# Router ties inside the comparison, a gate read from one transposed weight, rope read from PSUM, and base rows on GpSimd

## The chip, the cores and the metric

One NeuronCore of a Trainium2 chip (core 0) runs one program from launch to its last store. The metric is the device time of that program in microseconds (us), median over runs; lower is better. TensorE multiplies (and transposes, as a multiplication with the identity), VectorE (DVE) does elementwise work and reductions, ScalarE (ACT) does activations and copies, GpSimd (POOL) does elementwise work and indirect DMAs, and the sync engine (SP) issues the other DMAs. Each engine takes its instructions in program order; they meet at semaphores.

## The reference, cut to what matters

Eight batches of 1024 tokens of 256 channels pass through a state-space mixer and then a feed-forward part in which only 127 tokens of a batch take part.

```python
h = _layernorm(x) * (1 + ca) + sa
x = x + ga * mixer(h)                 # projections, conv of 4 taps, b/c/dt, scan, group norm, gate, out
h = _layernorm(x) * (1 + cb) + sb     # x below is this h
weights = (h @ router_w)[..., 0] + router_b[0]
topv, topi = jax.lax.top_k(weights, 128)
sel_mask = weights > topv[:, -1]                  # the gate
sel_idx = sort(topi[:, :127])
x_sel, pos_sel, w_sel, m_sel = h, positions, weights and mask rows at sel_idx
q, k = rope(hn @ wq, pos_sel), rope(hn @ wk, pos_sel)   # hn = rmsnorm(x_sel); attention of 16 heads
x2 = x_sel + o + gelu(rmsnorm(x_sel + o) @ w1) @ w2
out = scatter(x2 * w_sel at sel_idx) + h * (1 - sel_mask)
x = x + gb * out
```

Every token thus gets a base row, `x + gb * (norm(x) * (1 + cb) + sb)`, and the 127 chosen ones are written over it.

## The kernel before

Everything is written out by hand: five instruction streams, about 180 semaphores, no scheduler. A batch `b` runs the mixer, and in the same instruction streams, piece by piece between the mixer's own steps, runs the feed-forward part of the batch before it, called `f = b - 1`. So batches 1 to 7 of the main loop each hold a mixer and a feed-forward part; batch 0 has only a mixer, and after the loop a tail runs the feed-forward part of batch 7 alone. The order on each engine is that of the code in its `batch(b, f)`.

A batch falls into these stages on TensorE: x and z projections (`x_proj`, `z_proj`, line 1815), the output projection of f (`out_`, 2020), the b and c projections by sums of quarters (`bc_product`, 1848) with the feed-forward steps of f in between, and the scan over 8 chunks of 128 tokens (`scan`). Places that matter here:

- **The rank.** `ffn_wrow` brings all 1024 router weights as a row to every partition (`wrow`, copied to the tile Eg by ScalarE). VectorE's `ffn_rank` compares each tile of 128 weights with the row: first eight equality products with a triangle of ones (`Pm`, line 1506), then for each tile a counting comparison (1513) and a comparison to which `Pm` is added (1515). TensorE's `ffn_rank` sums the result (2043) and waits for it (`G_ready`).
- **The gathered rows.** GpSimd's `gather` fetches the 127 rows, their mask rows and positions by indirect DMA. VectorE's `ffn_norm` makes `hn`; TensorE transposes it (`ffn_turn`, 2061) into PSUM bank `F_HNT`; ScalarE copies it.
- **Gate, angles, rope.** `ffn_gate` counts over the row how many weights reach a chosen token's weight (1557). `ffn_angles` makes the rope angles, `ffn_rope` copies q and k from PSUM to Eg (1604) and does four products (1614 to 1617) and a sum (1618) there. `dt_rows` (1285), `dt_cols` (1291) and `decay_steps` (1298 to 1304) are the mixer's own steps between them.
- **Scores and probabilities.** `ffn_scores` on VectorE takes four groups of heads: scale and mask (1634), row maximum (1639), its negative (1640); ScalarE's exponentials (1033) follow; `ffn_probs` divides (1647), and TensorE's `ffn_AT` (2125) transposes the result.
- **The base rows.** ScalarE's `second_norm` writes the normalised rows (881) into the tile hT (zs for f = 6, EC for f = 7) in two halves, late in the batch. VectorE's `base` does three operations of 128 x 512 for each of four pairs of row tiles: times the row `cg_`, plus the row `sg_` (both 1552), plus `xr` (1554). The two rows are folded by GpSimd (`fold_base_rows`, 744 and 745) after `F_AV`, the attention product. SP stores each pair (`base_stores`, 549) behind the mixer's carry transfers (`carries`, 558 and 567).
- **The start of the scan.** VectorE's `scan` begins with `masked(0)` (1359), `ffn_proc` (1675) and `weigh(0)` (1350); TensorE's second `turn_b` (1928) waits for `weigh(0)`. GpSimd multiplies the loaded carry factors (`carry_columns`, 707).

VectorE's order at this last place is:

```python
                    ffn_x1(f)
                    ffn_rest(f)
                bc_add(b, 1, 3, 1)
                for i, j in enumerate(BASE_ORDER):
                    base(f, j, i)
                scan(b, last)
```

## Time and profile before

| | |
|---|---|
| runs | 1394.89, 1397.89 and 1400.82 us, median 1397.89 |
| the profiled execution | 1396.7 us, of which the span from the first to the last instruction is 1395.0 |
| busy share of TensorE, VectorE, ScalarE, GpSimd | 93%, 75%, 49%, 34% |
| mean granted TensorE clock | 0.971 |
| period of one batch of the main loop (start of `x_proj` to the next) | 162.7 to 164.6 us |

Matmuls are pipelined, so a busy TensorE is not one at its peak. In the rows below a time is counted from the start of the span, a name left of `<-` is what an instruction writes, `xN` is how many instructions a row merges, and square brackets give the idle time before a row and what ended it.

### The profile page before, as it was taken

The page shows a single profiled execution, that of the slowest core. Times are in us where ns is not written, and L with a number is a line of the kernel's source. Part 1 is how long each engine was busy: PE and PEld are TensorE (multiplying, and loading weights), DVE is VectorE, ACT ScalarE, POOL GpSimd, SP SyncE. Part 2 cuts the span into 40 slices and gives each one's busy share as a digit, 9 for nine tenths or more (in the row PEclk, how much of TensorE's full clock was granted, in tenths as well). Part 3 has the DMA queues.
Part 4 walks back from the last instruction along what each step waited for, and adds up shares of the span by engine and source line. Part 5 has one row for each costly group of instructions (what it writes and reads, how often), then busy time and mean ns, then how long its engine had stood idle before and what let it go on. Part 6 is the DMA issues. An engine that isn't in the chain of part 4 may idle for free.

```text
span 1395.0 us, 28909 instructions
## 1 busy us (share of the span) xinstructions
PE 1292.6 (93%) x11278; PEld 984.0 (71%) x11285; DVE 1044.8 (75%) x2715; ACT 681.3 (49%) x1343; POOL 474.7 (34%) x523
## 2 busy tenths in 40 slices
PE   8999999899998999989998999989999896989985
PEld 4777678776877668776686767876778765867643
DVE  3637796878868787877968878687887879687672
ACT  4634445556274553735446553645537353463413
POOL 6217122541406323262224514163231621335130
PEclk9999999999999999999999999999999997999998
DMA  7014000430005100330004300051002300032010
GB/s 263 2 38 117 31 20 1 96 93 31 20 23 132 43 24 20 85 105 28 9 14 93 96 31 20 2 126 62 31 20 68 121 24 8 20 93 67 31 51 4
DMA packets 61783, 75.31 MB, mean 54 GB/s; under 512 B 8520, under 2 KB 48328, under 8 KB 61648
## 3 DMA queue, kind: packets, MB, share of 16 engines
q1 hardware_dynamic: 55632, 67.12, 16.8%
q0 software_dynamic: 6016, 6.35, 1.7%
q8 instruction: 90, 1.47, 0.4%
q14 instruction: 45, 0.37, 0.1%
HBM read 55.28 MB, written 18.11 MB: 53 GB/s over the span
## 4 chain that ended last, share of the span: by engine, by line
PE 66%; DVE 20%; issue 5%; ACT 5%; POOL 2%; DMA 1%; POOLq 0%; SPq 0%; DVEq 0%; ACTq 0%
PE ps L1848 17%; PE ps L1815 12%; PE ps L2020 8%; PE ps L1908 4%; DVE hT L1552 4%; PE ps L1956 3%; DVE EC L1513 2%; DVE Mt L1506 2%; PE ps L1898 2%; PE ps L1919 2%; PE ps L1971 2%; PE ps L1928 2%; PE ps L2125 2%; PE ps L2091 2%; ACT xT L901 1%
## 5 line engine op out<-in xcount | busy, mean ns | idle before, releaser
L1848 PE MATMUL ps<-hT,ws_s 128*128 128x256 f32 x896 | 212.8, 391 | 0.0
L1848 PEld LDWEIGHTS ps<-hT,ws_s 128*128 128x128 f32 x896 | 171.9, 195 | 23.6
L1253 DVE SCALAR_TENSOR_TENSOR xT<-xc,cols_s,xT 128x512 f32<-128x512 f32 x192 | 139.7, 774 | 2.4
L1848 PE MATMUL ps<-xT,wb_s 128*128 128x256 f32 x512 | 117.9, 384 | 3.3 <-ACT xT L908 3.2
L1815 PE MATMUL ps<-hT,wx_s 128*128 128x512 f32 x256 | 117.6, 603 | 0.0
L1815 PE MATMUL ps<-hT,wz_s 128*128 128x512 f32 x256 | 112.8, 593 | 0.1
L2020 PE MATMUL ps<-CT,xT 128*128 128x256 f32 x512 | 111.9, 379 | 0.9 <-DVE xT L1450 0.9
L1848 PEld LDWEIGHTS ps<-xT,wb_s 128*128 128x128 f32 x512 | 97.7, 193 | 20.6 <-issue 7.8
L2020 PEld LDWEIGHTS ps<-CT,xT 128*128 128x128 f32 x512 | 97.2, 190 | 17.8 <-issue 5.0
L1359 DVE TENSOR_TENSOR Mt<-ps,Eg 128x512 f32<-128x512 f32 x128 | 82.4, 684 | 34.1 <-PE ps L1956 31.5
L976 ACT ACTIVATE XB<-ps 128x512 f32<-128x512 f32 x64 | 38.3, 598 | 120.0 <-PE ps L1919 120.0
L965 ACT ACTIVATE Eg<-ps 128x512 f32<-128x512 f32 x128 | 69.4, 595 | 51.4 <-PE ps L1944 51.3
L707 POOL TENSOR_TENSOR EC<-EC,CT 128x512 f32<-128x512 f32 x64 | 91.8, 1459 | 0.6
L1815 PEld LDWEIGHTS ps<-hT,wz_s 128*128 128x128 f32 x256 | 47.9, 190 | 55.4 <-issue 54.2
L938 ACT ACTIVATE BT<-ps 128x512 f32<-128x512 f32 x64 | 38.0, 594 | 98.8 <-PE ps L1848 98.8
L1815 PEld LDWEIGHTS ps<-hT,wx_s 128*128 128x128 f32 x256 | 46.1, 190 | 50.4 <-issue 48.7
L756 POOL TENSOR_TENSOR rstdb<-rstdb,mhalf 128x2 f32<-128x2 f32 x32 | 25.6, 801 | 163.8 <-DVE rstdb L1486 163.8
L1956 PE MATMUL ps<-CT,BT 64*64 64x128 f32 x2048 | 73.6, 286 | 8.3 <-issue 7.3
L744 POOL TENSOR_TENSOR ftmp<-modrow 128x256 f32<-128x256 f32 x7 | 5.1, 726 | 207.5 <-PE ps L2138 207.5
L1956 PEld LDWEIGHTS ps<-CT,BT 64*64 64x64 f32 x2048 | 63.7, 143 | 16.7 <-issue 11.8
L1908 PE MATMUL ps<-Mt,XB 128*64 128x128 f32 x1024 | 73.0, 285 | 0.6 <-issue 0.6
L713 POOL TENSOR_TENSOR xT<-xT,cols_s 128x512 f32<-128x512 f32 x64 | 71.6, 1124 | 0.6
(327 smaller groups left out, 2838.1 us busy)
## 6 DMA issues: line engine op xcount, KB each, us to landing
EC<-carry_scratch SPq DMA_DIRECT2D x32, 512.0 KB, 9.2
xr<-x SPq DMA_DIRECT2D x8, 1024.0 KB, 10.1
x_scratch<-xr SPq DMA_DIRECT2D x32, 256.0 KB, 2.1
BT<-x SPq DMA_DIRECT2D x7, 1024.0 KB, 5.8
out<-hT SPq DMA_DIRECT2D x24, 256.0 KB, 5.9
CT<-woT SPq DMA_DIRECT2D x8, 512.0 KB, 6.4
modrow<-mod_scratch SPq DMA_DIRECT2D x8, 384.0 KB, 7.4
w_s<-w SPq DMA_DIRECT2D x2, 1024.0 KB, 12.2
```

Source lines behind the costliest of these rows:

```text
L707: g.tensor_tensor(s, s, CT[:, half, k, :], ALU.mult).then_inc(CE_ready, 1)
L713: g.tensor_tensor(s, s, cols_s[:, :, 5:6].broadcast_to([P, KC, P]), ALU.mult).then_inc(scaled_ready, 1)
L965: a.activation(Eg[:, s * HALF:(s + 1) * HALF], ps[s][:, :], ACT.Exp).then_inc(Eg_ready, 1)
L976: a.activation(XB[:, c % 2, 0, :], ps[6][:, :], ACT.Copy).then_inc(Xd_ready, 1)
L1253: ins = v.scalar_tensor_tensor(dst, xcv[:, m, half * HALF + tap:half * HALF + tap + HALF], cols_s[:, m, tap:tap + 1], dst, ALU.mult, ALU.add)
L1359: v.tensor_tensor(Mt[:, c % 2, s * HALF:(s + 1) * HALF], ps[2 + s][:, :], Eg[:, s * HALF:(s + 1) * HALF], ALU.mult).then_inc(Mt_ready, 1)
L1552: chR(dve, b, v.tensor_tensor(h2[:, q, :], h2[:, q, :], row.unsqueeze(1).broadcast_to([P, 2, D]), op))
L1815: ins = t_.matmul(bank[:, :], w[:, k, m * P:(m + 1) * P], hT[:, k, half * HALF:(half + 1) * HALF], start=k == 0, stop=k == KD - 1)
L1848: ins = t_.matmul(proj.bank(q)[:, i * HALF // 2:(i + 1) * HALF // 2], w[:, k, m * P:(m + 1) * P], rhs[:, k, :], start=p in (1, 5) and i + ...
L1908: ins = t_.matmul(y_tile(k, slice(64 * hh, 64 * hh + 64)), XB[:, c % 2, 0, h * STATE:(h + 1) * STATE], Mt[:, c % 2, r * HALF + k * P:r * H ...
L1956: ins = t_.matmul(ps[2 + s][d, k * P:(k + 1) * P], BT[r, c // 4, k, o + d.start:o + d.stop], CT[r, c // 4, k, chunk(c)], start=True, stop= ...
L2020: ins = t_.matmul(ps[4 + j][:, i * D:(i + 1) * D], xT[:, k, t * P:(t + 1) * P], wog_s[:, k, :], start=k == 0, stop=k == KC - 1)
```

## The change

- Ties: the triangle `tri` holds a tiny number (2 to the power of -126) in place of ones. The eight equality products are gone, and the comparison is one instruction per tile, `(row - weight) < tri`.
- Gate: TensorE's `ffn_turn` also transposes the column of the chosen tokens' weights into a spare part of bank `F_HNT`; the 128th of them is the threshold, and `ffn_gate` is one comparison of 128 x 1 against it in PSUM. It waits until ScalarE has read the bank, and TensorE's `ffn_qkv`, which writes the same bank again, waits for it (`gate_ready`). `ffn_angles` now comes before `dt_rows`.
- Rope: the four products read q and k from PSUM; the copy is gone.
- Base rows of f = 0 to 6: GpSimd does the twelve operations (`base_rows`) right after its `pads`, long before the scan; the normalised rows go to the tile Mt, and `cg_` and `sg_` to the tiles hn and x1s. ScalarE's `second_norm` is one block of eight after `ffn_v`, waiting for `F_MT + 1` and `F_MSEL`, after which Mt is free. VectorE's `ffn_x1` waits for all of it (`base_ready`), and `masked` for the stores out of Mt. SP issues the base stores ahead of the carries.

```diff
-BASE_ORDER = (1, 2, 0, 3)
+BASE_ORDER = (2, 0, 1, 3)
+TIE = 2.0 ** -126
...
             for b in range(1, NB):
                 x1_stores(b - 1)
+                base_stores(b - 1, BASE_ORDER)
                 carries(b)
-                base_stores(b - 1, BASE_ORDER)
...
+            def base_rows(b):
+                h2 = h2_(b)
+                pool.wait_ge(base_rows_ready, at(base_rows_ready, b, 1))
+                for i, j in enumerate(BASE_ORDER):
+                    q = slice(2 * j, 2 * j + 2)
+                    pool.wait_ge(hn2_ready, at(hn2_ready, b, 2 * i + 2))
+                    g.tensor_tensor(h2[:, q, :], h2[:, q, :], cg_(b)..., ALU.mult).then_inc(row_step, 1)
+                    pool.wait_ge(row_step, at(row_step, b, 2 * i + 1))
+                    g.tensor_tensor(h2[:, q, :], h2[:, q, :], sg_(b)..., ALU.add).then_inc(row_step, 1)
+                    pool.wait_ge(row_step, at(row_step, b, 2 * i + 2))
+                    g.tensor_tensor(h2[:, q, :], h2[:, q, :], xr[:, q, :], ALU.add).then_inc(base_ready, 1)
...
                 pads(b - 1)
+                fold_base_rows(b - 1)
+                base_rows(b - 1)
                 rest(b, b - 1, last=b == NB - 1)
...
             def second_norm(b, order):
                 for j in order:
                     act.wait_ge(mrsb_ready, at(mrsb_ready, b, j + 1))
+                    if b < NB - 1:
+                        act.wait_ge(*ffn.full(b, F_MSEL if j < 2 else F_MT + 1))
...
                     ffn_v(f)
+                    second_norm(f, BASE_ORDER)
...
                     ffn_AT(f)
-                    act.wait_ge(*proj.full(b, J_P(1, 7, 1)))
-                    second_norm(f, BASE_ORDER[0:2])
...
                 def masked(c):
+                    if c < 2 and later(b):
+                        for j in (2 * c, 2 * c + 1):
+                            dve.wait_ge(base_stored[j], at(base_stored[j], b - 1, 16))
...
                 for t in range(T):
-                    ins = v.scalar_tensor_tensor(Pm[:, t, :], wrow[:, t * P:(t + 1) * P], wcol[:, t:t + 1],
-                                                 tri[:, :], ALU.is_equal, ALU.mult)
-                chR(dve, b, ins)
-                for t in range(T):
...
-                    v.scalar_tensor_tensor(Gt[t][:, 0:P], wrow[:, t * P:hi_], wj, Pm[:, t, :],
-                                           ALU.is_lt, ALU.add).then_inc(G_ready, 1)
+                    v.scalar_tensor_tensor(Gt[t][:, 0:P], wrow[:, t * P:hi_], wj, tri[:, :],
+                                           ALU.subtract, ALU.is_lt).then_inc(G_ready, 1)
...
             def ffn_gate(b):
-                chR(dve, b, v.tensor_scalar(junkt, wrow[:, :], sm[:, 11:12], None, ALU.is_ge, ALU.add,
-                                            accum_out=sm[:, 12:13]))
-                chR(dve, b, v.tensor_scalar(sm[:, 13:14], sm[:, 12:13], KSEL - 0.5, None, ALU.is_ge))
+                dve.wait_ge(*ffn.read(b, F_HNT))
+                v.tensor_tensor(sm[:, 13:14], sm[:, 11:12], ffn.bank(F_HNT)[:, D + KSEL - 1:D + KSEL], ALU.is_le
+                                ).then_inc(gate_ready, 1)
...
                 if f is not None:
+                    dve.wait_ge(base_ready, at(base_ready, f, 4))
                     ffn_x1(f)
...
                 bc_add(b, 1, 3, 1)
-                if f is not None:
-                    for i, j in enumerate(BASE_ORDER):
-                        base(f, j, i)
                 scan(b, last)
...
+                if threshold:
+                    pe.wait_ge(wsel_ready, at(wsel_ready, b, 1))
+                    t_.transpose(bank[:, D:D + P], sm[:, 11:12].broadcast_to([P, P]), ident[:, :])
```

How the instructions stand on the engines that wait or are waited for. First VectorE in batch 1, from the end of `ffn_rest` and the last `bc_add` into the scan, before (hT holds the base rows, Mt the masked scores, XB the weighted tokens):

```order
L1669 TENSOR_TENSOR ftmp<-ftmp 128x256
L1270 TENSOR_TENSOR BT<-BT,ps 128x2x256
L1552 TENSOR_TENSOR hT<-hT,ftmp 128x512 x2
L1554 TENSOR_TENSOR hT<-hT,xr 128x512
...
L1359 TENSOR_TENSOR Mt<-ps,Eg 128x512 x2
L1675 SCALAR_TENSOR_TENSOR ftmp<-ps,sm,modrow 128x256
L1350 TENSOR_TENSOR XB<-ps,dw 128x512
```

The three lines of 1552 and 1554 stand there four times. The same place on VectorE of the changed kernel:

```order
L1676 TENSOR_TENSOR ftmp<-ftmp 128x256
L1279 TENSOR_TENSOR BT<-BT,ps 128x2x256
L1371 TENSOR_TENSOR Mt<-ps,Eg 128x512 x2
L1682 SCALAR_TENSOR_TENSOR ftmp<-ps,sm,modrow 128x256
L1359 TENSOR_TENSOR XB<-ps,dw 128x512
```

Nothing stands between the last `bc_add` and `masked(0)` any more. GpSimd in the changed kernel, from the end of `x_half_sums` over the two pads and the folded rows to the carry columns (before, the rows from 776 to 782 are not there):

```order
L689 TENSOR_TENSOR hT<-xT,hT 128x512
L800 MEMSET EC 128x32x16
L801 MEMSET ftmp 128x512
L742 TENSOR_TENSOR ftmp<-modrow 128x256
L743 TENSOR_TENSOR ftmp<-modrow 128x256
L776 TENSOR_TENSOR Mt<-Mt,ftmp 128x512
L779 TENSOR_TENSOR Mt<-Mt,ftmp 128x512
L782 TENSOR_TENSOR Mt<-Mt,xr 128x512
...
L805 TENSOR_TENSOR sm<-sm,mhalf 128x1
L696 TENSOR_TENSOR dec<-EC,ones4 128x4x4
L705 TENSOR_TENSOR EC<-EC,CT 128x512 x4
```

The group of 776, 779 and 782 stands there four times: twelve operations moved from VectorE's scan start to GpSimd's middle of the batch. ScalarE in the changed kernel, from the two activations of `softplus` on (before, the row of 894 is not at this place, but stands as two rows of four after the copies of `ffn_AT` and after `ffn_hnbT`):

```order
L934 ACTIVATE xc<-xc 128x64
L936 ACTIVATE xc<-xc 128x64
L1026 ACTIVATE ftmp<-ps 128x8x16 x2
L894 ACTIVATE Mt<-xr,mrsb,rstdb 128x256 x8
L951 ACTIVATE BT<-ps 128x2x256
L940 ACTIVATE xc<-xc 128x64
L951 ACTIVATE BT<-ps 128x2x256
L1039 ACTIVATE EC<-ps 128x512 x2
```

The eight rows of `second_norm` now stand in front of the copies of two projections (951), the logarithm (940) and the copies of the transposed q and k (1039).

## Rows read from the trace of the kernel before

**Rows 1.** The page: the chain that ended last, its shares by engine.

```profile
PE 66%; DVE 20%; issue 5%; ACT 5%; POOL 2%; DMA 1%; POOLq 0%; SPq 0%; DVEq 0%; ACTq 0%
```

**Rows 2.** Waits, whole span: us in total, times, longest us.

```profile
PE ps L1928 <- DVE XB L1350: 31.7, 8, 4.8
PE ps L2043 <- DVE Mt L1515: 17.4, 8, 5.4
```

**Rows 3.** TensorE's timeline in batch 5: start, us, engine, line, what.

```profile
848.73 0.50 PE L2043 MATMUL ps<-ones_b,EC 128*128 128x1 bf16 x14 [1.46 <-DVE Mt L1515]
...
875.66 2.75 PE L2091 MATMUL ps<-wqkv_s,ftmp 128*128 128x512 f32 x8
...
897.48 3.11 PE L2125 MATMUL ps<-ident,EC 128*127 128x128 f32 x16 [0.40 <-DVE EC L1647]
...
925.01 0.98 PE L1928 MATMUL ps<-ident,BT 128*128 128x128 f32 x4 [4.81 <-DVE XB L1350]
...
930.47 0.60 PE L1928 MATMUL ps<-ident,BT 128*128 128x128 f32 x4
...
932.22 0.61 PE L1898 MATMUL ps<-EC,Sst 64*64 64x128 f32 x16
...
934.74 0.60 PE L1928 MATMUL ps<-ident,BT 128*128 128x128 f32 x4
```

**Rows 4.** TensorE's timeline in batch 6: the rank and the projection after it.

```profile
1013.39 0.50 PE L2043 MATMUL ps<-ones_b,EC 128*128 128x1 bf16 x14 [1.47 <-DVE Mt L1515]
1039.09 2.75 PE L2091 MATMUL ps<-wqkv_s,ftmp 128*128 128x512 f32 x8
```

**Rows 5.** Stretches: start:end, us, TensorE busy (instructions), its weight loads, VectorE, ScalarE, GpSimd, granted clock, DMA share, GB/s.

```profile
849.00:853.00 4.00, 4.00 (x48) 3.15 (x45) 3.08 (x11) 0.00 (x0) 0.00 (x0) 0.64 0.00 0
1013.00:1017.00 4.00, 3.42 (x54) 2.84 (x55) 2.92 (x14) 0.60 (x1) 0.00 (x0) 1.00 0.02 6
925.00:929.00 4.00, 3.99 (x54) 3.09 (x56) 1.45 (x3) 1.09 (x2) 2.82 (x2) 0.57 0.01 4
```

**Rows 6.** VectorE's timeline in batch 5.

```profile
837.35 3.24 DVE L1506 SCALAR_TENSOR_TENSOR Mt<-Eg,wcol,tri 128x128 f32<-128x128 f32 x8 [0.76 <-ACT Eg L993]
888.34 0.69 DVE L1634 SCALAR_TENSOR_TENSOR EC<-ps,Sst 128x508 f32<-128x508 f32 x1 [6.80 <-PE ps L2113]
905.35 0.42 DVE L1655 TENSOR_TENSOR ftmp<-ftmp,ps 128x256 f32<-128x256 f32 x1 [0.42 <-PE ps L2148]
909.78 1.41 DVE L1552 TENSOR_TENSOR hT<-hT,ftmp 128x512 f32<-128x512 f32 x2
917.88 3.43 DVE L1552 TENSOR_TENSOR hT<-hT,ftmp 128x512 f32<-128x512 f32 x2
922.69 1.28 DVE L1359 TENSOR_TENSOR Mt<-ps,Eg 128x512 f32<-128x512 f32 x2
```

**Rows 7.** ScalarE's timeline in batch 5.

```profile
885.02 1.08 ACT L1026 ACTIVATE EC<-ps 128x512 f32<-128x512 f32 x2 [0.74 <-PE ps L2102]
901.12 2.07 ACT L881 ACTIVATE hT<-xr,mrsb,rstdb 128x256 f32<-128x256 f32 x4
916.78 1.08 ACT L965 ACTIVATE Eg<-ps 128x512 f32<-128x512 f32 x2
```

**Rows 8.** GpSimd's timeline: two rows of batch 5, one of the tail.

```profile
903.44 0.72 POOL L744 TENSOR_TENSOR ftmp<-modrow 128x256 f32<-128x256 f32 x1 [29.45 <-PE ps L2138]
914.13 6.63 POOL L707 TENSOR_TENSOR EC<-EC,CT 128x512 f32<-128x512 f32 x4
1323.62 2.62 POOL L766 TENSOR_TENSOR EC<-EC,CT 128x512 f32<-128x512 f32 x2 [5.92 <-ACT EC L881]
```

**Rows 9.** VectorE's groups by line: busy us, mean ns of one, idle before.

```profile
L1580 DVE TENSOR_SCALAR ftmp<-ftmp,sm 128x256 f32<-128x256 f32 x8 | 9.5, 1184 | 2.1 <-POOL sm L792 2.1
L1640 DVE TENSOR_SCALAR mx<-mx 128x4 f32<-128x4 f32 x32 | 5.4, 170 | 1.1
L1662 DVE TENSOR_SCALAR ftmp<-ftmp,sm 128x256 f32<-128x256 f32 x8 | 2.8, 353 | 5.3 <-POOL sm L792 5.3
```

More of the change, by code:

```diff
@@ L46 @@
 DT_FLOOR = 2.0 ** -60
-BASE_ORDER = (1, 2, 0, 3)
-CHAINS = {"A": 4, "V": 9, "D": 8, "S": 3, "G": 20, "R": 46}
+BASE_ORDER = (2, 0, 1, 3)
+TIE = 2.0 ** -126
+CHAINS = {"A": 4, "V": 9, "D": 8, "S": 3, "G": 20, "R": 33}
 PER_BATCH = {}
@@ L250, in h2_ @@
         def h2_(b):
-            if b == NB - 1:
-                rows = EC[:, 0:T * D]
-            elif b == NB - 2:
-                rows = zs[:, 2:4, :].rearrange("p k n -> p (k n)")
-            else:
-                rows = hT[:, :, :].rearrange("p k n -> p (k n)")
+            rows = EC[:, 0:T * D] if b == NB - 1 else Mt[:, :, :].rearrange("p a n -> p (a n)")
             return rows.rearrange("p (t n) -> p t n", t=T)
@@ L309, in cg_ @@
         def cg_(b):
-            return CT[:, 1, 0, D:2 * D] if b == NB - 1 else vza
+            return CT[:, 1, 0, D:2 * D] if b == NB - 1 else hn
         def sg_(b):
-            return CT[:, 1, 1, 0:D] if b == NB - 1 else vzb
+            return CT[:, 1, 1, 0:D] if b == NB - 1 else x1s
         vz = ftmp[:, 3:5, :].rearrange("p a n -> p (a n)").rearrange("p (h n) -> p h n", h=FH)
@@ L407, in adaln_block @@
         base_step = sig("base_step", 8)
+        row_step = sig("base_row_step", 8)
         x1_stored = sig("x1_stored", 64)
@@ L422, in adaln_block @@
         hn_ready = sig("ffn_hn_ready")
+        wsel_ready = sig("selected_weights_ready")
+        gate_ready = sig("threshold_gate_ready")
         mclamp_ready = sig("mask_clamped")
@@ L540, in x1_stores, with base_stores @@
                                  xr[:, rows, :]).then_inc(x1_stored, 16)
-            def base_stores(b, order):
-                for i, j in enumerate(order):
+            def base_stores(b, order, first=0):
+                for i, j in enumerate(order, first):
                     rows = slice(2 * j, 2 * j + 2)
@@ L617, in _ @@
             link(g.tensor_copy(identb[:, :], ident[:, :]))
-            link(g.memset(tri[:, :], 1.0))
+            link(g.memset(tri[:, :], TIE))
             link(g.affine_select(out=tri[:, :], in_=tri[:, :], compare_op=ALU.is_gt, fill=0.0,
@@ L742, in fold_base_rows @@
                 if b < NB - 1:
-                    pool.wait_ge(*ffn.full(b, F_AV))
+                    pool.wait_ge(*ffn.full(b, F_HNT))
                 g.tensor_tensor(cg_(b), modrow[:, 1, :], modrow[:, 2, :], ALU.mult)
@@ L859, in ln_rows @@
                 act.wait_ge(mc_ready, at(mc_ready, b, 1))
-                if half == 0 and isinstance(b, int) and b > 1:
-                    for j in range(4):
-                        act.wait_ge(base_stored[j], at(base_stored[j], b - 2, 16))
                 for k in range(KD):
@@ L1148, in _ @@
             f = NB - 1
-            for j in range(4):
-                act.wait_ge(base_stored[j], at(base_stored[j], f - 1, 16))
             z_silu(f, 0, 0)
@@ L1603, in ffn_rope @@
                 bank = ffn.bank(F_QK)
-                ins = v.tensor_copy(qk, bank[:, :])
-                ins.then_inc(ffn.drain(F_QK), 1)
-                dve.wait_ge(*ffn.read(b, F_QK))
                 dve.wait_ge(sin_ready, at(sin_ready, b, 1))
                 dve.wait_ge(qkz_ready, at(qkz_ready, b, 1))
-                q4 = qk.rearrange("p (h a n) -> p h a n", a=2, n=HD // 2)
+                q4 = bank[:, :].rearrange("p (h a n) -> p h a n", a=2, n=HD // 2)
+                c4 = qk.rearrange("p (h a n) -> p h a n", a=2, n=HD // 2)
                 r4 = rt.rearrange("p (h a n) -> p h a n", a=2, n=HD // 2)
@@ L1615, in ffn_rope @@
                 chR(dve, b, v.tensor_tensor(r4[:, :, 1, :], q4[:, :, 0, :], sinb, ALU.mult))
-                v.tensor_tensor(q4[:, :, 0, :], q4[:, :, 0, :], cosb, ALU.mult)
-                chR(dve, b, v.tensor_tensor(q4[:, :, 1, :], q4[:, :, 1, :], cosb, ALU.mult))
+                v.tensor_tensor(c4[:, :, 0, :], q4[:, :, 0, :], cosb, ALU.mult)
+                v.tensor_tensor(c4[:, :, 1, :], q4[:, :, 1, :], cosb, ALU.mult).then_inc(ffn.drain(F_QK), 1)
+                dve.wait_ge(*ffn.read(b, F_QK))
                 v.tensor_tensor(qkr[:, :, :, 0:HD].rearrange("p s h n -> p (s h) n"),
@@ L1707, in batch @@
                     ffn_mask(f)
+                if f is not None:
+                    ffn_angles(f)
                 dt_rows(b)
@@ L1710, in batch @@
                     ffn_gate(f)
-                    ffn_angles(f)
                 dt_cols(b)
@@ L1751, in _ @@
             ffn_mask(f)
+            ffn_gate(f)
             ffn_angles(f)
-            ffn_gate(f)
             ffn_rope(f)
@@ L2054, in ffn_idx, with ffn_turn @@
                 ins.then_inc(ffn.fill(F_IDX), 1)
-            def ffn_turn(b, q, src):
+            def ffn_turn(b, q, src, threshold=False):
                 if q >= 4:
@@ L2085, in ffn_qkv @@
                 pe.wait_ge(*ffn.read(b, F_HNT))
+                pe.wait_ge(gate_ready, at(gate_ready, b, 1))
                 for q, o, w in parts:
@@ L2223, in batch @@
                     pe.wait_ge(hn_ready, at(hn_ready, f, 1))
-                    ffn_turn(f, F_HNT, hn)
+                    ffn_turn(f, F_HNT, hn, threshold=True)
                 dt_proj(b)
@@ L2298, in _ @@
             pe.wait_ge(hn_ready, at(hn_ready, f, 1))
-            ffn_turn(f, F_HNT, hn)
+            ffn_turn(f, F_HNT, hn, threshold=True)
             ffn_qkv(f, ((F_QK, 0, 2 * D),))
```

9 lines of the change are left out of this document (5 added, 4 removed).

## The prediction

> **What bounds the kernel now.** I read the page first. Of the chain that ended last 66% lies on TensorE, 20% on VectorE [rows 1]. TensorE is busy nearly all the time, so a gain must come from one of its stops, or from the clock it is granted, and an edit elsewhere is worth only what it takes off such a stop. Therefore I read TensorE's waits next. Two of them are at edits of this change: 31.7 us in which the second `turn_b` (line 1928) waits for VectorE's `weigh(0)` (1350), and 17.4 us in which the sums of the rank (2043) wait for the comparison (1515) [rows 2].
>
> The timeline of batch 5 shows both in place, and a third that matters: the transposes of the probabilities (2125) start 0.40 us late, behind VectorE's division 1647 [rows 3]. That is a place without slack: whatever makes VectorE later there moves TensorE by as much.
>
> Each of the two long stops has a second price, in the clock. From the rank's sums to the projection of q and k (2091), batch 5 takes 875.66 - 848.73 = 26.93 us [rows 3], batch 6 takes 1039.09 - 1013.39 = 25.70 us for the same rows after the same wait [rows 4]. The stretch behind the wait was granted 0.64 of the clock in batch 5 and 1.00 in batch 6 [rows 5]. The fall costs 1.23 us; it is there in five of batches 1 to 6. Behind the stop at the scan the clock was 0.57 [rows 5]. From there to the next `turn_b` it takes 930.47 - 925.01 = 5.46 us; one step later it takes 934.74 - 930.47 = 4.27, but with the state product 1898, which the first step does not have; its row of 0.61 overlaps its neighbours a little [rows 3], so I take off 0.55. That leaves 3.72, and the fall costs 1.74 us.
>
> **The change, part by part.**
>
> *Ties.* The eight equality products take 3.24 us just before the comparison [rows 6], more than the 1.47 that TensorE waits, so in batches 1 to 6 the wait goes: 6 x 1.47 = 8.8 us, and with it five falls of the clock, 5 x 1.23 = 6.2. The longest wait, 5.4 [rows 2], is batch 7's; the removal shortens it by about the same 3.24, of which I take 3.0 and leave the clock as it is. The remaining 17.4 - 8.8 - 5.4 = 3.2 is the tail's. There GpSimd still makes base rows beside the comparison, as at 1323.62 [rows 8], and they pace VectorE; I count nothing for the tail (bounds: 0, and 3.2 if the whole wait goes).
>
> *Base rows, what is removed.* VectorE's twelve operations stand between `ffn_rest` and `masked(0)`: the first two take 1.41 us, 0.7 each; once GpSimd multiplies its carry columns beside them, two take 3.43, 1.7 each [rows 6]. They end at 922.69, when `masked(0)` begins. ScalarE has the first decay tile ready at 916.78 + 1.08 = 917.86 [rows 7]. Without the twelve, `masked(0)` is done by 918.6, then `ffn_proc` waits for the last feed-forward product, which TensorE ends just before it arrives at this stop, and `weigh(0)` (of the size of the 0.69 us operations) follows, near 920.5. TensorE arrives at 925.01 - 4.81 = 920.20 [rows 3], so 0.3 to 0.4 of the wait stays. Batch 0 has no base rows and almost no wait; over the seven others the sum is 31.7 - 7 x 0.4 = 28.9 us. A stop of 0.40 did not lower the clock at the probabilities, so its price goes too: 7 x 1.74 = 12.2.
>
> *Base rows, what is added.* GpSimd's twelve cost 2.62 / 2 = 1.31 us each by the tail's row and 6.63 / 4 = 1.66 by the carry columns beside VectorE [rows 8], together 15.7 to 19.9 us. The cover is its idle stretch of 29.45 us ahead of the folded rows, which ends at 903.44 [rows 8]. The first normalised rows can come when TensorE has read the masks, about 880; the twelve then end at 896 to 900. The first to wait is `ffn_x1` on VectorE at 905.35 [rows 6]: 5 to 9 us of cover, and nothing behind it stalls (behind it on VectorE stand `ffn_rest`, `bc_add` and the scan; SP's carry transfers stand behind the base stores, and need factors that ScalarE makes after 900 anyway). The stores thus start earlier than now, not later.
>
> The Trainium skill's page GPSIMD Engine Reference, section on which engine to select, says not to put elementwise work with two inputs on GpSimd, as VectorE is about twice as fast; the rows agree, 1.31 against 0.7. By that rule the move loses 12 x 0.6 = 7 us of engine time a batch; by the rows it is paid in time in which GpSimd is idle, so it stands in no term.
>
> *What the twelve disturb.* They now run beside the scores, 888.34 to 900 [rows 6]. An operation of VectorE on SBUF can be held up by GpSimd's: line 1580 takes 1184 ns beside GpSimd's work where the same form on line 1662 takes 353 [rows 9]. Reductions and operations from PSUM do not show this. Of the scores' operations ahead of the first division only the negative of the maxima is such a form, 1640, four per batch at 170 ns [rows 9], a TENSOR_SCALAR like 1580 but of 4 elements. No row shows so small a one beside a long operation of GpSimd. Bounds: nothing; or 1184 - 353 = 0.83 each, 3.3 in all. I take half an operation of GpSimd, 0.65 each, as the form is that of 1580: 2.6, and one of the four is swallowed by VectorE's idle time behind ScalarE's copies, so 1.9 us. (`decay_steps`, before the scores, has such forms too, but the 6.80 us of idle time behind it cover them.) TensorE at 2125 has no slack: 7 x 1.9 = 13.3 us lost. Its stop there grows to 2.3; a stop of 1.47 mostly lowered the clock. Behind this one stand transposes that follow VectorE's divisions of 0.7 us each and could mostly run slower unseen, so I take 0.3 of the 1.23: 7 x 0.3 = 2.1 lost.
>
> The Trainium skill's page SBUF — State Buffer, section on its two separate sides, says that GpSimd and a VectorE operation that uses its second port or has two SBUF inputs exclude each other for a whole instruction. By that rule each 1640 that meets an operation of GpSimd waits for its end, which is the forecast; without it, rival A holds. The rows bear it out at 256 elements [rows 9], and none shows it at 4.
>
> *Gate, angles, rope.* They shorten VectorE's work behind `dt_rows`; VectorE then waits 6.80 us for TensorE ahead of the scores [rows 6], so this is worth nothing; that idle time is also the cover should the gate wait for ScalarE's reading of its bank. TensorE gets one more transpose, 0.60 / 4 = 0.15 us: 7 x 0.15 = 1.1 lost.
>
> *ScalarE's eight rows in the middle.* 2 x 2.07 = 4.1 us [rows 7], from about 879 as the earlier angles let it begin its sequence a little sooner. Before the copies of q and k at 885.02 it idles 0.74, and before that in two more gaps; I take it as absorbed. Without that cover TensorE's scores would be up to 1 us late, 7 us in all.
>
> **Sum.** 8.8 + 3.0 + 6.2 + 28.9 + 12.2 - 1.1 - 13.3 - 2.1 = 42.6 us. The profiled execution took 1396.7; 1396.7 - 42.6 = 1354. The median, 1397.9, is 0.1% from it. This kernel can be told from no change by about 0.5%, 7 us.
>
> **Rivals.**
> - *A. The small operations do not wait for GpSimd.* [...] Against: 1580. Then 13.3 and 2.1 are not lost: 1354 - 15.4 = 1339. Chance 0.32.
> - *B. The clock still falls.* At the rank the wait was not what lowered it (TensorE there also does single-column products), so 6.2 is not gained, and behind the probabilities the full 7 x 1.23 = 8.6 is lost in place of 2.1: 1354 + 6.2 + 6.5 = 1367. For it: 1.47 was enough five times. Against: batch 6. Chance 0.13.
> - *C. Base rows late, slower than before.* If GpSimd's twelve end after 905.35, each microsecond is a wait of VectorE at `ffn_x1`, with the scan and the carries behind it. To eat 42.6 and 7 more takes 49.6 / 7 = 7 us past it, an end at 912.4, 32.4 us for twelve, 2.7 each. Rows show at most 1.66. Chance 0.04, above 1404.
> - *D. The stop at the scan comes back by another wait*, as `masked` now waits for the base stores out of Mt, which must end by 917.9; the twelve end by 900, which leaves them some 18 us. Then 41 of the gain are gone and the sum is about 1.5: 1395, no change. Chance 0.04.
>
> The forecast itself has 0.47, with 1346 to 1362 as its own range (the second bound of 1640, 0.7 more per batch, and 1 us late on ScalarE on the one side; half the stall on the other). The range of all reaches from A less the tail's 3.2 and 1 of batch 7's, 1335, to B with 6 us of ScalarE's lateness, 1373. Chances: faster 0.92, same 0.04, slower 0.04.
>
> **What would show it.** TensorE's wait at `turn_b` falls to about 0.4 a batch, the one at the rank goes in batches 1 to 6 and is some 2.4 in batch 7, with a clock of 1.00 behind both; the wait at the transposes of the probabilities grows from 0.4 to 2.3 (under A it stays); the 1640 grow to 0.8 each (170 ns under A); GpSimd has twelve rows of 1.3 to 1.7 that end before `ffn_x1`, which shows no wait for them; no wait of TensorE for the gate. The prediction is wrong if the base rows are late, if ScalarE's block delays the copies of q and k by over 1 us, or if the clock does not recover.

## The result and the profile after

The changed kernel takes 1362.73 us (median of 4 runs, 1362.08 to 1364.44) against 1397.37 us before (4 runs): a ratio of 0.9752, 95% interval 0.9729 to 0.9775, so 34.6 us faster. The forecast was 1354 (1335 to 1373): the sign and most of the size were right, the gain of 42.6 was 8 us too large. The profiled execution has a span of 1361.3 us, 33.7 less than before, and shows where the rest went.

First TensorE's waits (us in total, times, longest us). Lines of the changed kernel are a few higher than before: 1934 was 1928, 2049 was 2043, 2135 was 2125, 1872 the transposes of the dt columns (1866), 1879 the cumulated sums (1873).

```profile
span 1361.3 us, 28821 instructions
...
PE ps L1872 <- DVE xc L1294: 10.8, 7, 1.6
...
PE ps L2135 <- DVE EC L1654: 6.0, 8, 1.0
...
PE ps L1854 <- DVE CT L1279: 4.0, 6, 0.7
PE ps L1879 <- DVE xc L1311: 3.8, 7, 0.6
PE ps L2049 <- DVE Mt L1523: 3.6, 2, 2.4
PE ps L1934 <- DVE XB L1359: 3.3, 8, 0.4
```

Against [rows 2], the stop at the scan fell from 31.7 to 3.3 us (2.8 was forecast) and the one at the rank from 17.4 to 3.6 (5.6 was forecast; it goes in batches 1 to 6, and 1.2 in batch 7 and 2.4 in the tail stay). Three stops are new (1872, 1854, 1879), and the one at the probabilities doubled. The timeline of TensorE in batch 4 shows them in place, and the scan's second `turn_b` with 0.42, as in every batch from 1 to 7, where [rows 3] have 4.81 for batch 5:

```profile
698.42 0.41 PE L1872 MATMUL ps<-ident,xc 128*128 128x128 f32 x2 [1.55 <-DVE xc L1294]
...
707.21 0.41 PE L1879 MATMUL ps<-xc,upto 128*128 128x64 f32 x2 [0.56 <-DVE xc L1311]
...
718.09 1.99 PE L1854 MATMUL ps<-xT,ws_s 128*128 128x256 f32 x8 [0.65 <-DVE CT L1279]
...
722.61 3.11 PE L2135 MATMUL ps<-ident,EC 128*127 128x128 f32 x16 [0.80 <-DVE EC L1654]
...
745.79 0.66 PE L1934 MATMUL ps<-ident,BT 128*128 128x128 f32 x4 [0.42 <-DVE XB L1359]
```

Behind the two old stops the clock is at full speed now, where [rows 5] have 0.64 and 0.57 (the scan's start in batch 4, and behind the rank in batch 5; the clock is the third number from the end):

```profile
746.00:750.00 4.00, 4.00 (x83) 3.49 (x82) 3.37 (x7) 1.27 (x4) 3.27 (x3) 1.00 0.01 4
832.00:836.00 4.00, 3.81 (x25) 3.08 (x24) 3.96 (x11) 0.97 (x2) 0.00 (x0) 1.00 0.01 2
```

VectorE's timeline of batch 4 names what is late. First the angles (the rows from 1597 to 1601) and `dt_rows` (1294) behind them, then `decay_steps` (1307 to 1313), then two of the negated maxima (1647):

```profile
692.39 1.11 DVE L1597 TENSOR_SCALAR ang<-invf,posf 128x16 f32<-128x16 f32 x1
693.54 1.22 DVE L1598 SCALAR_TENSOR_TENSOR trn<-ang,phase 128x16 f32<-128x16 f32 x1
694.79 0.89 DVE L1600 TENSOR_SCALAR trn<-trn 128x16 f32<-128x16 f32 x1
695.72 0.65 DVE L1601 TENSOR_SCALAR trn<-trn 128x16 f32<-128x16 f32 x1
...
697.80 0.48 DVE L1294 TENSOR_SCALAR xc<-ps,bdt_s 128x256 f32<-128x256 f32 x1
...
703.44 0.93 DVE L1307 SCALAR_TENSOR_TENSOR xc<-xc 128x64 f32<-128x64 f32 x1
704.41 1.32 DVE L1308 TENSOR_TENSOR xc<-xc,arow 128x64 f32<-128x64 f32 x1
705.76 1.30 DVE L1311 COPY xc<-xc 128x64 f32<-128x64 f32 x1
706.98 1.28 DVE L1313 TENSOR_SCALAR xc<-xc 128x64 f32<-128x64 f32 x1
...
713.58 1.28 DVE L1647 TENSOR_SCALAR mx<-mx 128x4 f32<-128x4 f32 x1
...
716.20 1.25 DVE L1647 TENSOR_SCALAR mx<-mx 128x4 f32<-128x4 f32 x1
717.36 0.68 DVE L1279 TENSOR_TENSOR CT<-CT,ps 128x512 f32<-128x512 f32 x1
```

GpSimd at the same times (two half sums, the two pads and the first folded row, the first two of the twelve, and those beside the negations):

```profile
691.66 1.81 POOL L687 TENSOR_TENSOR hT<-xT 128x512 f32<-128x512 f32 x1
693.41 1.31 POOL L689 TENSOR_TENSOR hT<-xT,hT 128x512 f32<-128x512 f32 x1
694.65 0.54 POOL L800 MEMSET EC<- 128x512 f32 x1
695.12 0.54 POOL L801 MEMSET ftmp<- 128x512 f32 x1
695.60 0.73 POOL L742 TENSOR_TENSOR ftmp<-modrow 128x256 f32<-128x256 f32 x1
...
703.01 1.28 POOL L776 TENSOR_TENSOR Mt<-Mt,ftmp 128x512 f32<-128x512 f32 x1 [5.99 <-ACT Mt L894]
704.37 1.27 POOL L779 TENSOR_TENSOR Mt<-Mt,ftmp 128x512 f32<-128x512 f32 x1
...
713.57 1.26 POOL L782 TENSOR_TENSOR Mt<-Mt,xr 128x512 f32<-128x512 f32 x1
...
716.14 1.27 POOL L779 TENSOR_TENSOR Mt<-Mt,ftmp 128x512 f32<-128x512 f32 x1
717.50 1.27 POOL L782 TENSOR_TENSOR Mt<-Mt,xr 128x512 f32<-128x512 f32 x1
```

An operation of 4 elements begins at 713.58 and ends at 714.86; GpSimd's began at 713.57 and ended at 714.83. It is the length of GpSimd's operation, not of its own. So it is in all seven batches: an operation of the angles, of `decay_steps` or of the negations that starts beside one of GpSimd's ends 0.02 to 0.09 us after it (1600 after the second of the two pads). Each of these small operations takes about 0.2 us where GpSimd is idle.

**Where the time went.** I take the starts of TensorE's lines as marks and sum the differences of before and after over batches 1 to 7:

| stretch on TensorE | gained, us | forecast |
|---|---|---|
| `out_` to the rank | 13.8 | 11.8 |
| rank to the dt transposes | -5.0 | 6.2 - 1.1 |
| q, k, v projections to the turned q, k | -5.5 | 0 |
| scores to the transposes of the probabilities | -8.7 | -13.3 - 2.1 |
| second feed-forward product, scan, to the next `out_` | 40.2 | 28.9 + 12.2 |
| all others | -0.8 | 0 |
| sum | 34.0 | 42.6 |

Ahead of batch 1 the run lost 1.8 us and in the tail it gained 1.4, so 33.7 in the span (to rounding). Ahead of batch 1 the profiles of all kernels here lie between 2.7 us later and 0.5 earlier than that of the kernel before, so no cause is named for the 1.8.

### The profile page after: what moved, and what is told of

It is laid out like the page before. It is cut to its first block, busy times and chain, and to the rows that moved or that the text cites. A ratio compares the mean times of both kernels' runs of the same rounds, so it can differ in the third digit from the quotient of the medians.

```text
span 1361.3 us, 28821 instructions
## 1 busy us (share of the span) xinstructions
PE 1275.1 (94%) x11286; PEld 966.9 (71%) x11293; DVE 996.1 (73%) x2543; ACT 683.4 (50%) x1343; POOL 561.1 (41%) x607
## 4 chain that ended last, share of the span: by engine, by line
PE 68%; DVE 20%; issue 5%; DMA 3%; POOL 1%; ACT 1%; POOLq 0%; SPq 0%; DVEq 0%; ACTq 0%
PE ps L1821 16%; PE ps L1854 14%; PE ps L2026 8%; PE ps L1914 4%; PE ps L1962 3%; PE ps L2170 2%; DMA BT<-x 2%; PE ps L2180 2%; DVE xT L1262 2%; PE ps L1925 2%; PE ps L1904 2%; DVE mx L1646 2%; PE ps L2135 2%; PE ps L2101 2%; DVE EC L1641 1%
## 5 line engine op out<-in xcount | busy, mean ns | idle before, releaser
L1854 PE MATMUL ps<-hT,ws_s 128*128 128x256 f32 x896 | 204.8, 381 | 0.0
L1854 PEld LDWEIGHTS ps<-hT,ws_s 128*128 128x128 f32 x896 | 167.1, 190 | 21.8
L705 POOL TENSOR_TENSOR EC<-EC,CT 128x512 f32<-128x512 f32 x64 | 79.9, 1276 | 0.6
L978 ACT ACTIVATE Eg<-ps 128x512 f32<-128x512 f32 x128 | 69.4, 595 | 19.7 <-PE ps L1950 19.6
L1962 PE MATMUL ps<-CT,BT 64*64 64x128 f32 x2048 | 67.2, 270 | 8.9 <-issue 8.0
L805 POOL TENSOR_TENSOR sm<-sm,mhalf 128x1 f32<-128x1 f32 x24 | 14.4, 600 | 147.5 <-DVE sm L1667 116.6
L711 POOL TENSOR_TENSOR xT<-xT,cols_s 128x512 f32<-128x512 f32 x64 | 67.2, 1051 | 12.5 <-PE ps L1925 11.9
L951 ACT ACTIVATE CT<-ps 128x512 f32<-128x512 f32 x64 | 37.9, 592 | 66.8 <-PE ps L1854 66.8
L1962 PEld LDWEIGHTS ps<-CT,BT 64*64 64x64 f32 x2048 | 57.9, 133 | 16.3 <-issue 10.7
```

What stands on the lines that cost most here:

```text
L705: g.tensor_tensor(s, s, CT[:, half, k, :], ALU.mult).then_inc(CE_ready, 1)
L711: g.tensor_tensor(s, s, cols_s[:, :, 5:6].broadcast_to([P, KC, P]), ALU.mult).then_inc(scaled_ready, 1)
L951: a.activation((BT if p in (2, 6) else CT)[:, half, 2 * g:2 * g + 2, quarter(0, p in (2, 4))], proj.bank(q)[:, :].rearrange("p (m n) -> p ...
L978: a.activation(Eg[:, s * HALF:(s + 1) * HALF], ps[s][:, :], ACT.Exp).then_inc(Eg_ready, 1)
L1854: ins = t_.matmul(proj.bank(q)[:, i * HALF // 2:(i + 1) * HALF // 2], w[:, k, m * P:(m + 1) * P], rhs[:, k, :], start=p in (1, 5) and i + ...
L1962: ins = t_.matmul(ps[2 + s][d, k * P:(k + 1) * P], BT[r, c // 4, k, o + d.start:o + d.stop], CT[r, c // 4, k, chunk(c)], start=True, stop= ...
```

## The experiments

Each kernel was run five or six times beside the kernel before, whose medians lay between 1395.1 and 1399.9 us; so a difference of a few us between two experiments is read from the stretches of their profiles and not from the times alone. My theory after the result: all new stops of TensorE are one thing, small VectorE operations held until GpSimd's current operation ends, at three places: the angles (beside the half sums, the pads and the folded rows), `decay_steps` and the negated maxima (beside the base rows). The rivals are in the expectations.

**Angles back behind the gate.**

```diff
-                if f is not None:
-                    ffn_angles(f)
                 dt_rows(b)
                 if f is not None:
                     ffn_gate(f)
+                    ffn_angles(f)
```

> The changed kernel with the rope angles put back behind the gate, where they stood before. Theory: beside GpSimd's half sums and folded rows the small angle operations are held, so dt_rows is late and TensorE's transposes of the dt columns wait 1.55 us and lose 0.17 of overlap, per batch. Behind dt_rows nothing of the mixer waits for the angles, so 7 x 1.72 = 12.0 us go: 1362.7 - 12.0 = 1350.7. Rival: the angles' result comes about 1 us later, ScalarE's table load and its eight normalised rows start that much later, and TensorE waits for the copies of q and k instead: 7 us lost again, 1357 to 1358. A second rival, that the stop is not the angles' at all: no change, 1362 to 1364.

Measured: 1351.12 us (1349.29 to 1355.21), ratio 0.9676 (0.9654 to 0.9698). The stretch from the rank to the dt transposes gains 11.9 us, as forecast, and the copies of q and k are on time. What I had not forecast: the stop at 1879 goes too (5.5 us), since the rows of ScalarE and with them the twelve start later, after `decay_steps` (in batch 4 this ends at 696.4 and the twelve begin at 697.1); and the stop at the probabilities grows by 2.8, with 2.3 more for a slower clock behind it in two batches.

**Angles where they are, GpSimd waits for them.**

```diff
+                if half and later(b):
+                    pool.wait_ge(ang_ready, at(ang_ready, b - 1, 1))
                 g.tensor_tensor(t[:, 2], x22, x12, ALU.subtract).then_inc(x_summed, 1)
```

> The changed kernel with the angles left ahead of dt_rows, and GpSimd made to wait for them between the second and the third half sum, so that nothing large runs on GpSimd beside the angles. Theory (held by GpSimd): the angle operations, 0.65 to 1.22 us each now, fall to 0.17 to 0.23, dt_rows comes before TensorE needs it, the wait goes: 1350.7, as with the angles moved back; the half sums come about 2.5 us later and are still in time for their product. Rival (the ten operations ahead of dt_rows cost by their own number and by their waits on each other): the angle operations stay at 0.65 to 1.22, the stop stays, and the later half sums may stop TensorE once more: 1363 to 1370.

Measured: 1353.99 us (1352.53 to 1356.08), ratio 0.9691 (0.9670 to 0.9712). The order on VectorE is that of the changed kernel, and only GpSimd moved; the same 11.9 us come back in the same stretch. So what made `dt_rows` late was not the ten operations but GpSimd beside them. VectorE's groups (busy us, mean ns) have the first two angles at their own length:

```profile
L1599 DVE TENSOR_SCALAR ang<-invf,posf 128x16 f32<-128x16 f32 x8 | 1.9, 234 | 0.3
L1600 DVE SCALAR_TENSOR_TENSOR trn<-ang,phase 128x16 f32<-128x16 f32 x8 | 1.4, 176 | 0.3
```

**Base rows wait for `decay_steps`**, in two runs of the same kernel.

```diff
                 pool.wait_ge(base_rows_ready, at(base_rows_ready, b, 1))
+                pool.wait_ge(da_ready, at(da_ready, b + 1, 2))
```

> The changed kernel with GpSimd's base rows made to wait for the end of decay_steps. Theory (held by GpSimd): the four small operations of decay_steps fall from 0.9 to 1.3 us each to about 0.2, TensorE's cumulated sums, which wait 0.56 us and lose 0.2 of overlap per batch, come on time: 7 x 0.78 = 5.5 us, so 1357.2; GpSimd's twelve end about 1 us later, still some 8 us ahead of ffn_x1. Rival: the stop comes from rope and from ScalarE's logarithm, which the base rows do not touch: no change, 1362 to 1364, and the four stay long.

Measured: 1363.47 us (1359.01 to 1369.38), ratio 0.9764 (0.9738 to 0.9789): no gain in the median, where I expected 5.5. In the profile, of the fastest run, the mechanism holds: the operations of `decay_steps` are at their own length, and the stretch up to the turned q and k gains 5.5 us.

```profile
L1309 DVE TENSOR_TENSOR xc<-xc,arow 128x64 f32<-128x64 f32 x8 | 1.8, 225 | 0.3
```

But the twelve end later and the two small stops ahead of the probabilities (0.65 and 0.80) became one of 1.62, behind which the clock fell in one batch. The other runs were longer and had a lower mean clock, the longest 0.984 at 1369.4 us where the first had 0.992. A second run of the kernel was to tell whether that is the spread:

> The kernel whose base rows wait for decay_steps, once more. Its first profile (1359.0 us, mean granted clock 0.992) had the stop at the cumulated sums gone and one long stop of up to 1.6 us at the probabilities, with a clock fall behind it in one batch; its other runs spread to 1369.4 us, and their mean granted clock falls with the time, to 0.984. Theory: in those runs the clock falls behind the probabilities in most batches, at 1.1 to 1.5 us each, 6 more of them being 8 us. If the profile falls on such a run, it shows 5.9 to 6.3 us in place of 4.77 from the transposes of the probabilities to the attention product in most batches, and a time of 1363 to 1369. Rival: the clock is the same, and what spreads is transfers at the start or the GpSimd rows: no batch, or one, with the longer stretch, whatever the time.

Measured: 1364.14 us (1362.89 to 1369.00), ratio 0.9776 (0.9755 to 0.9798). Five of the seven batches now take 5.71 to 6.24 us from these transposes to the attention product, the other two 4.77. Two batches of the profile, TensorE's timeline and the clock behind the stop:

```profile
242.37 3.63 PE L2136 MATMUL ps<-ident,EC 128*127 128x128 f32 x16 [1.62 <-DVE EC L1655]
...
883.43 3.11 PE L2136 MATMUL ps<-ident,EC 128*127 128x128 f32 x16 [1.62 <-DVE EC L1655]
```

```profile
242.00:246.00 4.00, 3.37 (x17) 3.08 (x18) 3.79 (x14) 3.09 (x10) 0.00 (x0) 0.76 0.09 31
...
883.00:887.00 4.00, 3.17 (x19) 2.67 (x20) 3.80 (x14) 3.57 (x11) 0.00 (x0) 1.00 0.10 34
```

The same kernel, the same stop of 1.62 us: once the 4 us behind it have a mean clock of 0.76, once of 1.00. Each fall costs 0.9 to 1.5 us; the four more of this profile are 4.7 us of the 5.4 by which its span is longer than the first. So the 5.5 us were gained and given back: 1.2 to 1.4 for the longer stop itself, and 1.4 in the first profile or 6.1 in this one as clock. Why the same stop lowers the clock in one batch and not in another stays open.

**No negation of the maxima.** The scores are written with the opposite sign.

```diff
-  float(HD) ** -0.5, msel..., ALU.mult, ALU.add).then_inc(ffn.drain(q), 1)
+  -float(HD) ** -0.5, msel..., ALU.mult, ALU.subtract).then_inc(ffn.drain(q), 1)
-  chR(dve, b, v.tensor_reduce(mx[:, h], scr[:, h, 0:NSEL], AX.X, ALU.max))
-  v.tensor_scalar(mx[:, h], mx[:, h], -1.0, None, ALU.mult).then_inc(mx_ready, 1)
+  v.tensor_reduce(mx[:, h], scr[:, h, 0:NSEL], AX.X, ALU.min).then_inc(mx_ready, 1)
...
-  bias=mx[:, h:h + 1], accum_out=...
+  bias=mx[:, h:h + 1], scale=-1.0, accum_out=...
```

> The changed kernel without the four negations of the row maxima: the scores are written with the opposite sign, the reduction takes their minimum, and the exponential multiplies by -1; the probabilities are the same numbers. Theory: the four held negations (626 ns each on average) are the whole of the 1.33 us per batch that the stretch from the scores to the transposes of the probabilities has lost (8.7 us in all), and the 0.40 us that TensorE waited there before goes too, as 4 x 0.17 us are saved even against the kernel before: 1362.7 - 8.7 - 2.8 = 1351. Rival: the divisions, which read two tiles of SBUF beside GpSimd, or ScalarE's exponentials set the transposes; then only the 0.17 us each are saved, at most 7 x 0.7 = 4.8: 1358 or above.

Measured: 1351.83 us (1348.79 to 1355.79), ratio 0.9671 (0.9647 to 0.9695). The stretch from the scores to the probabilities gains 11.7 us (forecast 8.7 + 2.8), and TensorE does not wait there any more in the main loop. It runs on through both places (batch 4):

```profile
713.01 1.89 PE L1853 MATMUL ps<-xT,ws_s 128*128 128x256 f32 x8
...
716.59 3.11 PE L2134 MATMUL ps<-ident,EC 128*127 128x128 f32 x16
```

So the divisions and the exponentials were not what TensorE waited for.

**The edits together,** each as shown above: first the angles back and no negation; then no negation and GpSimd waiting at both places (for the angles and for `decay_steps`).

> The changed kernel with both edits that removed a stop: the angles back behind the gate, and no negation of the maxima. Theory (all new stops come from small operations held by GpSimd): with the angles back the stop of decay_steps had gone by itself, as ScalarE's rows and GpSimd's twelve start later; its remaining stop, at the probabilities (11.2 us in all with falls of the clock behind it in some batches), goes with the negations. Between the scores and the transposes of the probabilities a batch then takes 9.96 us as without the negations alone, against 12.04: 1351.1 - 7 x 2.1 = 1336.5, and 2 us less for the falls of the clock: 1334 to 1337. Rival: the later twelve now end too late or hold the divisions, which read two tiles of SBUF, and the two gains do not add: 1343 or more.

Measured: 1340.96 us (1338.77 to 1341.32), ratio 0.9609 (0.9592 to 0.9626); 4 us more than expected. From the scores to the transposes six batches take the expected 9.96 us, but from there to the attention product 5.62 in place of 4.77, at a full clock; batch 7 loses its time ahead of the transposes (11.04).

> The changed kernel with the angles left where it puts them, GpSimd waiting for them between its half sums, the base rows waiting for decay_steps, and no negation of the maxima. Theory: the three stops go by three different edits and their prices add: 1362.7 - 9.7 - 5.5 - 12 = 1335.5, the same as with the angles moved back, since both remove the same three holds. Rival: the later half sums or the later base rows cost something of their own, which would show as TensorE waiting for the half sums or VectorE's ffn_x1 waiting for the base rows: 1340 or more.

Measured: 1339.63 us (1338.97 to 1341.12), ratio 0.9605 (0.9589 to 0.9622); again 4 us more than expected, here as 10.78 in place of 9.96 up to the transposes. Both are one collision with the last of the twelve operations, which now end at the divisions. In the first kernel it meets the second division, 1.54 us from 709.54 beside an operation that ends at 710.54, and in the second kernel the first one. VectorE and GpSimd of the second kernel in batch 4:

```profile
705.93 1.51 DVE L1656 TENSOR_TENSOR EC<-EC,den 128x508 f32<-128x508 f32 x1
707.36 0.17 DVE L1655 RECIPROCAL den<-den 128x4 f32<-128x4 f32 x1
707.55 0.69 DVE L1656 TENSOR_TENSOR EC<-EC,den 128x508 f32<-128x508 f32 x1
```

```profile
705.62 1.27 POOL L785 TENSOR_TENSOR Mt<-Mt,xr 128x512 f32<-128x512 f32 x1
```

The first division starts at 705.93 beside an operation that ends at 706.89, and takes 0.82 us more than the next one.

**Half of the base rows on VectorE, in its idle time ahead of the scores.** To the kernel with GpSimd waiting for the angles and without the negations this adds:

```diff
                 decay_steps(b)
                 if f is not None:
+                    for i, j in enumerate(BASE_ORDER[:2]):
+                        base(f, j, i)
                     ffn_scores(f, (0, 1))
...
+                pool.wait_ge(base_ready, at(base_ready, b, 2))
-                for i, j in enumerate(BASE_ORDER):
+                for i, j in enumerate(BASE_ORDER[2:], 2):
```

> The kernel without the negations, with the angles ahead of dt_rows and GpSimd waiting for them, in which VectorE makes the first two pairs of base rows itself (six operations) in its idle 7.1 us between decay_steps and the scores, and GpSimd makes the other two pairs when VectorE is done. Theory: what is left of the holds is one division beside GpSimd's last operation (1.51 us for 0.69, which shows as 0.82 us per batch between scores and transposes); with six operations in place of twelve GpSimd ends some 3 us ahead of the divisions, VectorE's six take 6 x 0.72 = 4.3 us of the idle 7.1, and nothing is held: 1339.6 - 7 x 0.82 = 1333.9. Rival: VectorE's six are late or slow (they read two tiles, and start behind ScalarE's rows), so the scores are late: 1340 or more.

Measured: 1334.03 us (1333.34 to 1336.74), ratio 0.9539 (0.9514 to 0.9565), and the fastest kernel of this study. All batches take 9.96 and 4.77 us in the two stretches. VectorE's six operations and GpSimd's six are never beside each other (VectorE, then the first and the last row of GpSimd, batch 4):

```profile
688.64 1.41 DVE L1563 TENSOR_TENSOR Mt<-Mt,ftmp 128x512 f32<-128x512 f32 x2
690.09 0.69 DVE L1565 TENSOR_TENSOR Mt<-Mt,xr 128x512 f32<-128x512 f32 x1
...
695.80 0.69 DVE L1644 SCALAR_TENSOR_TENSOR EC<-ps,Sst 128x508 f32<-128x508 f32 x1 [2.97 <-PE ps L2127]
```

```profile
692.96 1.27 POOL L779 TENSOR_TENSOR Mt<-Mt,ftmp 128x512 f32<-128x512 f32 x1 [7.54 <-DVE Mt L1565]
...
699.60 1.28 POOL L785 TENSOR_TENSOR Mt<-Mt,xr 128x512 f32<-128x512 f32 x1
```

**All of them on VectorE there,** the same edit with all four pairs, and none on GpSimd.

```diff
+                    for i, j in enumerate(BASE_ORDER[:4]):
+                        base(f, j, i)
                     ffn_scores(f, (0, 1))
...
                 fold_base_rows(b - 1)
-                base_rows(b - 1)
```

> The same, with all twelve operations on VectorE in that gap and none on GpSimd. It tells whether the gain came from GpSimd or from the place. Theory (the place): the stop at the scan stays away in any case (40 us), and twelve operations take 12 x 0.72 = 8.6 us of a gap of 7.1, so the scores come 1.5 us late, of which VectorE's wait of 0.95 between the second and the third group takes none, as ScalarE is late too: TensorE waits 1.0 to 1.5 us at the transposes, 1334 + 7 to 11 = 1341 to 1345, with a fall of the clock in some batches. Rival (the gain is GpSimd's taking the work off VectorE): VectorE is the bound all through the batch and the 12 x 0.7 us come back at the next stops: 1360 or more.

Measured: 1340.13 us (1339.70 to 1340.45), ratio 0.9579 (0.9555 to 0.9604). The scan's start is as short as with GpSimd; the stretch up to the probabilities takes 10.83 us. So the 40 us came from the place of the twelve operations in VectorE's order. That GpSimd makes half of them is worth 6 us; that it makes all of them is worth nothing (1339.63 with the last hold left), and in the changed kernel the holds beside them cost 5.5 + 8.7 = 14.2 us.

**The ties alone,** undone in the kernel with the angles back and no negation (the diff), and made alone in the kernel before (the same lines the other way).

```diff
-link(g.memset(tri[:, :], TIE))
+link(g.memset(tri[:, :], 1.0))
...
+                for t in range(T):
+                    ins = v.scalar_tensor_tensor(Pm[:, t, :], wrow[:, t * P:(t + 1) * P], wcol[:, t:t + 1],
+                                                 tri[:, :], ALU.is_equal, ALU.mult)
+                chR(dve, b, ins)
...
-                    v.scalar_tensor_tensor(Gt[t][:, 0:P], wrow[:, t * P:hi_], wj, tri[:, :],
-                                           ALU.subtract, ALU.is_lt).then_inc(G_ready, 1)
+                    v.scalar_tensor_tensor(Gt[t][:, 0:P], wrow[:, t * P:hi_], wj, Pm[:, t, :],
+                                           ALU.is_lt, ALU.add).then_inc(G_ready, 1)
```

> The kernel with the angles back and no negation, but with the eight equality products of the router comparison put back. It tells what the ties alone are worth, and whether the clock behind the rank falls because of the wait. Theory: TensorE's wait at the rank is there again, 1.47 with 0.17 of lost overlap in batches 1 to 6 and some 4 us in batch 7 (13.8 in all), and the clock falls behind it in most batches, 1.23 each (5 to 7 times): 20 to 22 us more than without, about 1356. Rival (the clock falls for another reason, or does not fall now that TensorE has no other stop in the batch): 14 us more, 1349 to 1350, with the granted clock at 1.00 behind the wait.

Measured: 1360.67 us (1356.98 to 1362.21), ratio 0.9757 (0.9739 to 0.9774), so 19.7 more than the 1340.96 of the same kernel with the ties changed. In its profile, of the fastest run, TensorE's wait is back and the stretch up to the rank is 13.9 us longer. The clock fell behind it in four of seven batches (26.8 to 27.4 us to the dt transposes in place of 25.6).

```profile
PE ps L2051 <- DVE Mt L1527: 17.1, 8, 5.1
```

> The kernel before with the tie comparison alone changed; gate, rope, angles and base rows as before. Theory: the rank's wait (13.8 us with its overlap) and the falls of the clock behind it (5 x 1.23 = 6.2) go, nothing else moves, as VectorE's time ahead of the scan is the same: 1397.5 - 20 = 1377.5. Rival: VectorE's chain from the comparison on (one-hot, gather, norm) is what TensorE waits for later, so the microseconds come back at another wait of the batch: 1385 or more.

Measured: 1378.59 us (1375.93 to 1380.09), ratio 0.9883 (0.9864 to 0.9902); 17 us less than the 1395.64 beside it, 19 less than the 1397.4 above. The stop at the scan is untouched:

```profile
PE ps L1925 <- DVE XB L1351: 31.7, 8, 4.8
...
PE ps L2040 <- DVE Mt L1512: 3.7, 2, 2.4
```

**Gate and rope undone** in the changed kernel: the count over the row and the copy out of PSUM are back, the transposed threshold is gone.

```diff
-  v.tensor_tensor(sm[:, 13:14], sm[:, 11:12], ffn.bank(F_HNT)[:, D + KSEL - 1:D + KSEL], ALU.is_le
-                  ).then_inc(gate_ready, 1)
+  chR(dve, b, v.tensor_scalar(junkt, wrow[:, :], sm[:, 11:12], None, ALU.is_ge, ALU.add,
+                              accum_out=sm[:, 12:13]))
+  chR(dve, b, v.tensor_scalar(sm[:, 13:14], sm[:, 12:13], KSEL - 0.5, None, ALU.is_ge))
...
+  ins = v.tensor_copy(qk, bank[:, :])
```

> The changed kernel with the gate and the rope as they were before (the count over the row, the copy out of PSUM), all else as changed. The prediction costed these two edits at nothing on VectorE and 0.15 us a batch lost on TensorE: 1362.7 - 1 = 1361.7. Rival: after the change VectorE's stretch from dt_rows to decay_steps is no longer idle; the longer gate makes dt_cols and so the logarithms later, the copy makes the decay steps later, and they meet GpSimd's base rows: the stop of TensorE's cumulated sums, 0.56 us now, grows by 0.7 to 1.4 us a batch: 1367 to 1372.

Measured: 1368.89 us (1368.66 to 1370.39), ratio 0.9789 (0.9763 to 0.9814): 6.2 us slower than with them, so the rival holds in kind. Of the 5.6 us between the two profiles 3.1 lie where it put them, 0.44 a batch in place of 0.7 to 1.4; the rest is spread over other stretches, 1.0 at most in one, and no cause is shown for it. TensorE's wait for the cumulated sums grew from 3.8 us to 6.9, both over seven batches:

```profile
PE ps L1881 <- DVE xc L1312: 6.9, 7, 1.0
```

## Why the prediction was off by 8 us

- **Base rows, what is removed: right.** 40.2 us against 41.1; 0.4 us of the wait stays, and the clock behind it stays at full speed.
- **Ties: right in size, a little low.** 13.8 against 11.8 at the rank; batch 7 gave 4.1 in place of 3.0. The two experiments on the ties alone give 17 to 20 us with the clock, where the prediction's terms are 11.8 + 6.2 = 18.0. The clock had also fallen in batch 7, which I left out: without the new stop the next stretch would have gained 6.9 us (-5.0 + 11.9), against 6.2 - 1.1.
- **Base rows, what is added: right.** Twelve operations of 1.27 us, which in batch 4 end at 718.8, 11.7 us ahead of `ffn_x1`; it never waits for them.
- **What the twelve disturb: right in kind, sized too high.** The negations grew from 170 to 626 ns in the mean over all, where I took 0.82. In batch 4 the last two of the four come after GpSimd's end. TensorE lost 8.7 us against 13.3. The loss came in two stops of 0.65 and 0.80, behind which the clock did not fall, so the 2.1 were not lost. The rule of the Trainium skill's page SBUF — State Buffer (section on SBUF's two separate sides), one engine blocked for the whole instruction of the other, agrees: 1.28 us beside 1.26.
- **The step that failed: "Gate, angles, rope" and the sentence that covers `decay_steps` by the 6.80 us of idle time.** I applied the hold to one line only. The angles moved from a time in which GpSimd was idle to one in which it makes half sums, pads and folded rows; four of them went from about 0.2 to 0.65 to 1.22 us, `dt_rows` came too late, and TensorE lost 11.9 us, where the prediction has 1.1 for the whole step. The same for `decay_steps`, 5.5 us in place of nothing: the idle time behind them covers VectorE's own scores, but TensorE's cumulated sums read their result long before. Of gate and rope I said "worth nothing"; with that cover gone they are worth 6.2 us.
- **ScalarE's eight rows: right.** The copies of q and k were on time; for the gate TensorE waits in the tail alone, 0.7 us.

The errors: -11.9 and -5.5 not foreseen; +4.6 and +2.1 at the probabilities, +2.0 at the rank and 1.8 behind it (6.9 for 5.1); -0.9 at the scan and -0.8 elsewhere: -8.6, which is 34.0 - 42.6. That the time came so near is in part luck: 17.4 us of loss that the prediction did not have were offset by 10.5 where it had counted too little gain or too much loss. The 1362.73 lies just above the 1346 to 1362 that it gave for its own mechanism. Rival B's 1367 is nearer, but its mechanism did not come: behind both old stops the clock recovered.
